# LayerNorm sums of units 1 to 7: added over the blocks of dims on VectorE and GpSimd, then 4 matmuls in place of 16

### Which function is being tuned?

```python
def _layer(x, wqkv, qs, ksc, wo, lg, lb, w1, b1, w2, b2):
    h = shift_token(x)              # second half of the dims comes from the token before
    ...                             # qkv, l2norm, rotary, local attention over windows of 512
    x = x + o @ wo
    h = shift_token(x)
    mu = h.mean(-1, keepdims=True)
    var = h.var(-1, keepdims=True)
    h = (h - mu) / jnp.sqrt(var + 1e-05) * lg + lb
    h = h @ w1 + b1
    a, g = jnp.split(h, 2, axis=-1)
    h = a * jax.nn.gelu(g, approximate=False)
    return x + h @ w2 + b2
```

### What was edited?

For units 1 to 7 VectorE sums h over the 8 blocks in f32 with two strided reductions and an addition. ScalarE squares the blocks into f32 instead of casting them, and GpSimd adds the squares one after the other. VectorE splits both sums into a hi and a lo part in bf16, and 4 matmuls, behind step 4, sum them over the partitions. The halo copy, the reductions and the split of the first sum stand ahead of gate 0; the split of the second stands behind gate 3. Unit 0 stays as it was.

```diff
 def pe_ln(k, t, n, kt):
-    if kt == 0 and n == 0:
+    if kt == 0:
         t.wait_ge(k.a_v, 8)
...
+def pe_lnsum(k, t, n):
+    t.wait_ge(k.v_wo, n * 8 + 8)
+    t.wait_ge(k.v_lo, 2 * n)
+    b = ln_banks(k, n)
+    for i in range(2):
+        for h in range(2):
+            ins = t.matmul(b[i], k.ones[:], k.lhl(i, h), start=h == 0, stop=h == 1)
+    ins.then_inc(k.mm_l, 1)
...
             pe_w1(k, t, f, j)
-            if f + 1 < NU and 1 <= j <= 4:
-                pe_ln(k, t, f + 1, 2 * j - 2)
-                pe_ln(k, t, f + 1, 2 * j - 1)
+            if f + 1 < NU and j == 4:
+                pe_lnsum(k, t, f + 1)
...
+def act_sqf(k, a, n, kt):
+    if kt == 0:
+        a.wait_ge(k.v_hl, n + 1)
+        if n >= 2:
+            a.wait_ge(k.mm_a, (n - 1) * NJ)
+    if kt >= 4:
+        a.wait_ge(k.g_sa, (n - 1) * 7 + max(kt - 4, 1))
+    a.wait_ge(k.v_wo, n * 8 + kt + 1)
+    a.activation(k.sqf(n, kt), k.hsh(n % NC, kt), AF.Square).then_inc(k.a_sqf, 1)
...
 def act_ln_step(k, a, n, j):
-    if j < 4:
-        act_cast_l(k, a, n, 2 * j)
-        act_cast_l(k, a, n, 2 * j + 1)
+    if j < 2:
+        for kt in range(4 * j, 4 * j + 4):
+            act_sqf(k, a, n, kt)
...
+def dve_ln_sum(k, v, n):
+    c = n % NC
+    v.wait_ge(k.v_wo, n * 8 + 8)
+    v.wait_ge(k.v_hl, n + 1)
+    v.wait_ge(k.v_t, n * 8)
+    v.wait_ge(k.a_app, n * 8)
+    v.reduce_sum(k.lsum(0), k.u[:, c, 0:4, 1:C + 1].rearrange('p k t -> p t k'), axis=AXX).then_inc(k.v_s1, 1)
+    v.reduce_sum(k.lpart(), k.u[:, c, 4:8, 0:C].rearrange('p k t -> p t k'), axis=AXX).then_inc(k.v_s1, 1)
+    v.wait_ge(k.v_s1, 3 * n - 1)
+    v.tensor_add(k.lsum(0), k.lsum(0), k.lpart()).then_inc(k.v_s1, 1)
+
+def dve_ln_hilo(k, v, n, i):
+    if i == 0:
+        v.wait_ge(k.v_s1, 3 * n)
+    else:
+        v.wait_ge(k.g_sa, n * 7)
+    v.tensor_copy(k.lhl(i, 0), k.lsum(i)).then_inc(k.v_hi, 1)
+    v.wait_ge(k.v_hi, 2 * n - 1 + i)
+    v.tensor_sub(k.lhl(i, 1), k.lsum(i), k.lhl(i, 0)).then_inc(k.v_lo, 1)
...
 def dve_ln_step(k, v, n, j):
-    if j == 0:
-        dve_halo_l(k, v, n)
-    if j < 4:
-        dve_ln_sq(k, v, n, 2 * j)
-        dve_ln_sq(k, v, n, 2 * j + 1)
+    if j == 3:
+        dve_ln_hilo(k, v, n, 1)
...
         for j in range(NJ):
+            if f + 1 < NU and j == 0:
+                dve_halo_l(k, v, f + 1)
+                dve_ln_sum(k, v, f + 1)
+                dve_ln_hilo(k, v, f + 1, 0)
             dve_gate(k, v, f, j)
...
+def pool_sa(k, g, n):
+    for kt in range(1, 8):
+        g.wait_ge(k.a_sqf, (n - 1) * 8 + kt + 1)
+        if kt > 1:
+            g.wait_ge(k.g_sa, (n - 1) * 7 + kt - 1)
+        g.tensor_add(k.lsum(1), k.sqf(n, 0) if kt == 1 else k.lsum(1), k.sqf(n, kt)).then_inc(k.g_sa, 1)
...
     for n in range(2, NU):
+        pool_sa(k, g, n - 1)
         for i in range(8):
             pool_ri(k, g, n, i)
...
+    pool_sa(k, g, NU - 1)
```

More of the change, by code:

```diff
@@ L234, in __init__ @@
         self.a_m2 = sem('a_m2')
+        self.a_sqf = sem('a_sqf')
         self.a_ln = sem('a_ln')
@@ L255, in __init__ @@
         self.v_var = sem('v_var')
+        self.v_s1 = sem('v_s1')
+        self.v_hi = sem('v_hi')
+        self.v_lo = sem('v_lo')
         self.v_nb = sem('v_nb')
@@ L276, in __init__ @@
         self.g_ri = sem('g_ri')
+        self.g_sa = sem('g_sa')
     def hid(self, j):
@@ L320, in sqb, with sqf, lsum, lpart @@
         return v.bitcast(BF16)
+    def sqf(self, n, kt):
+        return self.stgF[:, n % 2, 2 * (kt % 4):2 * (kt % 4) + 2, :].rearrange('p a b -> p (a b)').bitcast(F32)
+    def lsum(self, i):
+        return self.tmp[:, i * 512:i * 512 + 512]
+    def lpart(self):
+        return self.tmp[:, 1024:1536]
+    def lhl(self, i, h):
+        o = 1024 + (2 * i + h) * 256
+        return self.tmp[:, o:o + 256].bitcast(BF16)
     def lnt(self, n, kt):
@@ L690, in pe_ln @@
 def pe_ln(k, t, n, kt):
-    if kt == 0 and n == 0:
+    if kt == 0:
         t.wait_ge(k.a_v, 8)
-    if kt == 0 and n >= 1:
-        t.wait_ge(k.v_wo, n * 8 + 8)
-    t.wait_ge(k.v_sq, n * 8 + kt + 1)
+    t.wait_ge(k.v_sq, kt + 1)
     b = ln_banks(k, n)
@@ L909, in act_cast_l @@
     a.activation(k.stgF[:, n % 2, kt, :], k.hsh(n % NC, kt), AF.Copy).then_inc(k.a_cl, 1)
+def act_sqf(k, a, n, kt):
[7 more added lines that the diff above has]
+    a.activation(k.sqf(n, kt), k.hsh(n % NC, kt), AF.Square).then_inc(k.a_sqf, 1)
 def act_ln_m2(k, a, n):
-    a.wait_ge(k.mm_l, n * 8 + 8)
+    a.wait_ge(k.mm_l, 8 + n)
     if n == 0:
```

### What did one profiled run look like?

The page is one execution under the profiler, slowest core; times in us unless marked ns, Lnnn a source line. Parts: engine busy times, 40 slices in busy tenths (PEclk is TensorE's granted clock), DMA queues, the critical chain, the costliest instruction groups (busy, mean ns, idle before and its releaser), DMA issues.

```text
span 1533.3 us, 22182 instructions; the slowest of 8 cores (1517.9 to 1533.3 us)
## 1 busy us (share of the span) xinstructions
PE 1427.6 (93%) x7040; PEld 641.9 (42%) x7040; DVE 711.5 (46%) x1342; ACT 622.9 (41%) x878; POOL 269.4 (18%) x223
## 2 busy tenths in 40 slices
PE   2678878999999999999999999999999999998988
PEld 1333333444444444443444444444444344443534
DVE  2678665463346534563446334643456244522312
ACT  4666456525552453434343545245333533300110
POOL 3456360121003100211012100300021002022020
PEclk8879999999999999999999999999999999999999
DMA  9989856867944699558965797452454337767773
GB/s 195 220 156 153 130 103 158 200 173 174 181 131 124 196 155 186 142 142 187 181 154 157 179 167 172 146 166 88 124 138 121 111 101 196 216 205 206 181 230 110
DMA packets 106976, 247.40 MB, mean 161 GB/s; under 512 B 33652, under 2 KB 43252, under 8 KB 103280
## 3 DMA queue, kind: packets, MB, share of 16 engines
q1 hardware_dynamic: 63568, 201.41, 46.0%
q0 software_dynamic: 42576, 44.12, 22.1%
q10 hardware_dynamic: 720, 0.46, 0.1%
HBM read 274.17 MB, written 54.52 MB: 214 GB/s over the span
## 4 chain that ended last, share of the span: by engine, by line
PE 80%; DMA 10%; DVE 3%; issue 3%; ACT 2%; POOL 2%; SPq 0%; ACTq 0%; DVEq 0%; POOLq 0%
PE psF L740 21%; PE psF L720 18%; PE psF L723 18%; PE psX L618 8%; DMA big<-w_b 5%; PE psX L681 3%; DMA big<-x 3%; PE psX L650 3%; PE psX L669 2%; PE psF L595 2%; PE psF L669 2%; DMA mask<-c_mask 1%; POOL big L1540 1%; PE psX L753 1%; DMA ssm<-big 1%
## 5 line engine op out<-in xcount | busy, mean ns | idle before, releaser
L740 PE MATMUL psF<-big 128*128 128x512 bf16 (+1 forms) x1408 | 340.6, 382 | 6.5 <-DMA big<-w_b 6.5
L720 PE MATMUL psF<-stgF,big 128*128 128x512 bf16 (+1 forms) x1408 | 334.4, 380 | 11.9 <-DMA big<-w_b 8.9
L723 PE MATMUL psF<-stgF,big 128*128 128x512 bf16 (+1 forms) x1408 | 332.9, 379 | 0.0
L1298 DVE SCALAR_TENSOR_TENSOR big<-psF,cols,gel 128x512 bf16<-128x512 f32 (+1 forms) x176 | 132.0, 750 | 365.3 <-PE psF L723 272.9
L988 ACT ACTIVATE gel<-psF,cols 128x512 bf16<-128x512 f32 (+1 forms) x176 | 120.0, 683 | 268.2 <-PE psF L720 267.6
L962 ACT ACTIVATE tmp<-psX,ebias 128x1024 bf16<-128x1024 f32 (+3 forms) x152 | 159.1, 1047 | 153.7 <-PE psX L650 153.0
L723 PEld LDWEIGHTS psF<-stgF,big 128*128 128x128 bf16 (+1 forms) x1408 | 138.1, 98 | 166.5 <-issue 0.8
L720 PEld LDWEIGHTS psF<-stgF,big 128*128 128x128 bf16 (+1 forms) x1408 | 135.2, 98 | 167.0 <-issue 20.5
L740 PEld LDWEIGHTS psF<-big 128*128 128x128 bf16 (+1 forms) x1408 | 125.8, 98 | 184.4 <-issue 65.4
L1267 DVE TENSOR_TENSOR tmp<-tmp,mask 128x256 bf16<-128x256 bf16 (+1 forms) x152 | 56.8, 375 | 202.5 <-ACT tmp L962 202.2
L618 PE MATMUL psX<-wq,stgA 128*128 128x512 bf16 x576 | 136.1, 379 | 0.0
(11 more groups left out here) (125 smaller groups left out, 1334.0 us busy)
## 6 DMA issues: line engine op xcount, KB each, us to landing
big<-w_b SPq DMA_DIRECT2D x336, 256.0 KB
big<-w_b SPq DMA_DIRECT2D x64, 672.0 KB
wq<-wqo_b SPq DMA_DIRECT2D x25, 1024.0 KB, 7.7
w_b<-w1p POOLq DMA_DIRECT2D x8, 2730.0 KB, 83.7
w_b<-w2p POOLq DMA_DIRECT2D x4, 2730.0 KB, 69.1
big<-x SPq DMA_DIRECT2D x16, 512.0 KB, 13.1
wq<-x SPq DMA_DIRECT2D x4, 2048.0 KB, 13.9
out<-wq SPq DMA_DIRECT2D x16, 512.0 KB, 4.6
```

Source lines behind the costliest of these rows:

```text
L720: ins = t.matmul(k.psF[0:ln, b + 1, :], w[:, (8 + kt) * ln:(9 + kt) * ln], k.stgF[:, f % 2, kt, :], start=kt == 0, stop=kt == 7)
L723: ins = t.matmul(k.psF[0:ln, b, :], w[:, kt * ln:(kt + 1) * ln], k.stgF[:, f % 2, kt, :], start=kt == 0, stop=kt == 7)
L740: ins = t.matmul(k.psF[:, m % 2, :], k.wring(n)[0:ln, j * 128:(j + 1) * 128], k.hid(j)[0:ln, :], start=j == 0, stop=j == NJ - 1)
L1298: v.scalar_tensor_tensor(k.hid(j)[0:ln, :], k.psF[0:ln, 2 * (j % 2), :], k.cols[0:ln, col:col + 1], k.gel[0:ln, j % 2, :], ALU.add, ALU.mu ...
```

### What were the times without the change?

| | |
|---|---|
| median of 3 runs | 1534.62 us (1534.29 to 1535.76) |
| profiled execution | 1535.1 us, span of its slowest core 1533.3 us |
| spans of the 8 cores | 1517.9 to 1533.3 us |
| PE busy | 1427.6 us, 93% of the span, 7040 matmuls |
| DVE, ACT, POOL busy | 711.5 us (46%), 622.9 us (41%), 269.4 us (18%) |
| chain that ended last | PE 80%, DMA 10%, DVE 3%, issue 3%, ACT 2%, POOL 2% |

### Did it help?

The edit cost 2.9% of the run time.

The changed kernel takes 1579.87 us (median of 4 runs, 1577.52 to 1584.09), the kernel before 1534.45 (with one run more than above); the ratio is 1.0286 with a 95% interval of 1.0269 to 1.0302, so it is slower by 45 us. All eight cores are longer: their spans went from 1517.9 to 1533.3 us up to 1551.5 to 1575.9. A few executions, in which the cores of one die showed a lower granted clock and a longer time, are left out of the ratios of the experiments.

A forecast was written before the change was run, and what follows sets the result against it. TensorE was taken to bound the kernel: 2.58 us a unit of removed matmuls, less a stall of about 1.6 us, keeps about 1.0 us a unit, 7 us in all, giving 1527.5 us, between 1518 and 1546.

The forecast's parts named there:

- The wait that it named: Start of a unit: step 2 of w1 must wait for gate 0, behind VectorE's added work; stall about 1.6 us.
- The saving per unit: TensorE in w1: 12 LN matmuls at 0.215 us go, 2.58 us a unit, 18.1 us over 7 units.
- All on the path: TensorE in w1: the whole 18.1 us of removed LN matmuls was claimed to lie on the path.
- weights may take a little of the gain: Ahead of w1: waits for weights, 8.9 us before the change, may take a little of the gain.
- The stall of 1.6 us a unit: TensorE before step 2 of w1: wanted at 603.90, gate 0 ends near 605.4, so about 1.6 us stall.
- one element per cycle: VectorE ahead of gate 0: each 2,048-element reduction runs at the short one's rate, estimated 2.2 to 2.3 us.
- the addition, cast and subtraction: VectorE ahead of gate 0, after the two reductions: taken at 0.8, 0.6 and 0.7 us.
- should cost nothing: GpSimd's seven additions: some 8.5 us, ending near 611 before step 4's matmuls end, so no cost.
- The slow side it named: VectorE's strided reductions at twice the time, 4.5 us each: loses about 24 us, 1559 us; chance of slower 0.20.

### Why was the prediction wrong?

The forecast was 1527.5 us, faster by 7; the kernel took 1579.9. The wait that it named was the right one, but its size was not, and two costs that it held at nothing came on top.

**The main cause.** The new VectorE block (halo copy, two reductions, addition, cast, subtraction) stands in program order ahead of gate 0. That gate is VectorE's product of the two halves of w1's step 0; it frees the bank of PSUM that step 2 writes, so step 2 waits for it. TensorE stood for 6.65 us in each of six units and 4.69 in the first (all waits for gates rose from 2.4 to 46.7 us in the profile's list), and then, at the lower clock, ran step 2 in 5.0 to 6.2 us instead of 3.45, another 15.9 in all. Against that the twelve matmuls saved 2.58 us a unit. With the same instructions and the block spread over gates 0 to 3, the stall and the slow step both vanish and the kernel is 8.6 us faster than before (ratio 0.9944, 0.9924 to 0.9964).

**The saving per unit was right in its place.** It was forecast as 12 matmuls at 0.215 us, 2.58 a unit: with the block spread, steps 0 to 4 of an undisturbed unit took 18.16 us in place of 20.72. "All on the path" was too much: with the twelve matmuls taken out and nothing added the kernel gained 14.6 us, not 18.1. A phase is w1 and then w2 of one unit; in five phases w1 got 2.3 us shorter, and in phases 3 and 6 it did not get shorter at all. There the list of waits of that run shows TensorE standing for weights ahead of w1's chains, 2.6 us in phase 3 and 2.9 in phase 6 on its slowest core, against 1.0 and 1.5 before; the prediction had said that weights may take a little of the gain.

**The stall of 1.6 us a unit was the term that failed: it measured 6.65.** Gate 0 was forecast to start 6.75 us after the last addition of the attention output and started 11.88 after it. First, the prediction took the reductions at one element per cycle, 2.2 to 2.3 us each, although the row that it named (512 bf16 elements in 680 ns) gives 2.7 us for four times the elements. They took 3.75, since they step from block to block; read in order of address they took 2.28. That step alone adds 2.9 us a unit. The Trainium skill, SBUF — State Buffer, section "Door 1: The DMA port swizzle", says that SBUF reads go by lines of 16 bytes and that each access crossing to another line pays a penalty. The two measurements fit this: each element of a strided sum is 2,052 bytes from the one before, and 3.75 - 2.28 = 1.47 us is what the stride costs over 2,048 elements; that the line of 16 bytes is the reason, no run here shows.

**Second, the addition, cast and subtraction** were taken at 0.8, 0.6 and 0.7 us; the row behind the first and the last (692 ns) holds with GpSimd idle, and the cast had no row. They took 1.09, 1.30 and 1.56, 1.85 us more, because the same change starts GpSimd's seven additions of the squares shortly before. Cut to 74 of 512 columns, those additions let the three run in 0.69, 0.43 and 0.69 us. The prediction said that GpSimd's additions "should cost nothing"; it looked only at whether their result came in time, which it did (10.2 us, ending at 624.7, with the matmuls that need it at 636.0), and not at what runs beside them. The Trainium skill, SBUF — State Buffer, section "Who interferes with whom", names this set: a VectorE operation with two SBUF inputs contends with a GpSimd operation that reads SBUF, a copy or cast in a two-port mode contends with GpSimd too, and the one that starts later waits; a reduction never contends on trn2. The trace agrees for the addition, the subtraction and the reduction, which took 3.71 and 3.73 us with GpSimd idle and busy; the cast was slowed too, but its mode is not in the trace.

**Third, the clock was left out.** A longer stall did not only cost its own length. In the stretches of 620 to 630 us the granted clock was 0.67 and 0.65, and step 2 took up to 2.77 us longer. No term of the sum stood for it, and it is over a third of the stall again (15.9 us against 45.8 of stall over the seven units).

**The slow side it named** was in part the right mechanism: reductions at twice the time, 1559 us, a time that its own range (to 1546) left out. They came in at 1.7 times, and the kernel was slower still, by the two costs that it did not hold. The run with GpSimd's additions cut short and the run with the reductions in order of address each took back about 25 us by their ratios and left a kernel at 1.0125 of before. So neither explains the loss by itself; the two together were not run. Of the runs made, only moving the block away from the gate turned the loss into a gain.

**What stays open** is why the spread kernel gains 8.6 us and not the 14.6 of the bare removal. The gap itself is not sharp: the intervals of the two ratios just overlap, and by the profiles w1 gained 9.0 and 11.4 us. A part of it can be seen in the traces. In phase 6 w1 of the spread kernel is 2 us longer than with the bare removal, on the mean of the cores, and on cores 0, 3 and 6 its LayerNorm matmuls wait 2.2 to 3.0 us for the split of the second sum. There GpSimd goes straight from its last square to additions of 1,024 elements, and the split runs beside them (core 0):

```profile
1258.07 8.99 POOL L1631 TENSOR_TENSOR wq<-wq,vx 128x1024 f32<-128x1024 f32 x4
1258.21 2.27 DVE L1261 CAST tmp<-tmp 128x512 bf16<-128x512 f32 x1 [0.57 <-POOL tmp L1583]
...
1260.58 2.42 DVE L1263 TENSOR_TENSOR tmp<-tmp 128x512 bf16<-128x512 f32 x1
...
1263.15 1.87 PE L727 MATMUL psX<-tmp,ones 128*128 128x512 bf16 x4 [3.04 <-DVE tmp L1263]
```

Cast and subtraction take 2.27 and 2.42 us here, 0.42 and 0.69 with GpSimd idle. On the other five cores TensorE waits 2.6 to 4.4 us for weights instead (with the bare removal 0.9 to 2.9, on seven cores). No run was made that takes either wait away.

### What carries over to other kernels?

Work that is moved off the busiest engine has to be placed by what its new engine does next in program order. What stands ahead of an operation that the busiest engine waits for costs all that goes beyond the slack: of the 11.9 us here, 6.65 were stall. The same work spread over the next gates cost far less: the kernel kept 8.6 us of the 14.6 that the bare removal gained. Price an operation by a row of the same type and the same access pattern, and for each addition on GpSimd look at which VectorE operations with two SBUF inputs, and which casts, run beside it. A stall of several microseconds on TensorE should be counted with the slower matmuls that may follow it, here 1.5 to 2.8 us a unit.

### What did the runs show of the hardware that was not expected?

A 2,048-element f32 reduction on VectorE took 3.75 us with neighbours in a sum 2,052 bytes apart, and 2.28 us with neighbours side by side. A copy of four columns on VectorE (`hq` from `u`) took 0.17 us in the kernel before and 1.05 (median) in the changed one, where it runs beside GpSimd's additions; with those cut to 74 columns it took 0.17 again, so the time is that of waiting for the other engine, not of the data. After equal stalls of 3.83 us, in the run with the reductions in order of address, step 2 took 5.14 to 6.24 us in five units of a core and 3.45, at full clock, in the last.
